# Head attention: probabilities x values three units at a time, with four probability buffers

### What is the reference?

```python
q = _w8a8_linear(x, wq, bq).reshape(B, N, H, D).transpose(0, 2, 1, 3)   # 32, 16 heads, 100, 16
k = (cond @ wk.T + bk).reshape(B, L, H, D).transpose(0, 2, 1, 3)        # L = 1444
v = (cond @ wv.T + bv).reshape(B, L, H, D).transpose(0, 2, 1, 3)
scores = jnp.einsum('bhnd,bhld->bhnl', q, k) * inv_sqrt_d + mask[:, None]
attn = jax.nn.softmax(scores, axis=-1)
o = jnp.einsum('bhnl,bhld->bhnd', attn, v)
return _w8a8_linear(o.transpose(0, 2, 1, 3).reshape(B, N, C), wo, bo)
```

### Which lines change?

Probabilities x values matmuls are issued after every third unit, for three units, in place of every second unit, for two. The probability buffers go from three to four; the two token buffers become one, which frees part of their memory. The key blocks move from units 2, 4, 6, 8, 10, 12 to 2, 4, 7, 9, 11, 13, and the value blocks from units 14, 16, 18, 20, 22, 24 to 15, 18, 19, 21, 24, 24. PRS is also what the waits of the exponentials count with.

```diff
--- before.py
+++ after.py
@@ -1129,10 +1129,10 @@
     KS = [k[:, 0:H * L].rearrange("p (h l) -> p h l", h=H) for k in KSF]
     V = [g.sb(f"values{u}", [P, CHUNKS, H, VW]) for u in range(2)]
     QS = [g.sb(f"hq_stack{u}", [STACK + MAXROWS, H, S], BF16) for u in range(2)]
-    PRS = 3
+    PRS = 4
     pr = [g.sb(f"probs{f}", [P, 2, HQ * S]) for f in range(PRS)]
     mk = [g.sb(f"hmask{u}", [S, L]) for u in range(2)]
-    xb = [g.sb(f"hx{u}", [S, D]) for u in range(2)]
+    xb = [g.sb("hx", [S, D])] * 2
     xo = [g.sb(f"hx_out{u}", [S, D]) for u in range(2)]
     oT = g.sb("hoT", [P, HQ * S])
     o = g.sb("ho", [S, D])
@@ -1169,12 +1169,12 @@
         end = CHUNKS if v < CHUNKS else UNITS
         left = len(maxes) - (len(MS) // 2 if v < CHUNKS else 0)
         SIDES[v] = [maxes.pop(0) for _ in range(left // (end - v))] + SIDES[v]
-    for x, v in zip(KEYS, (2, 4, 6, 8, 10, 12)):
+    for x, v in zip(KEYS, (2, 4, 7, 9, 11, 13)):
         SIDES[v].insert(0, x)
     SIDES[MAX_UNIT + 5].append(("rows", 0, 0))
 
     for s, x in enumerate(VALS):
-        SIDES[CHUNKS + 2 * s + 2].append(x)
+        SIDES[(15, 18, 19, 21, 24, 24)[s]].append(x)
     START = KEYS + VALS
     for step, v in enumerate(OUT_UNITS):
         SIDES[v].append(("out", step, -2))
@@ -1405,9 +1405,9 @@
 
             def weigh(b, u, v, prev):
 
-                if v and v % 2 == 0:
-                    values(b, u, v - 2, prev)
-                    values(b, u, v - 1, prev)
+                if v and v % 3 == 0:
+                    for n in (3, 2, 1):
+                        values(b, u, v - n, prev)
 
             def batch(b, u, masked, prev, order, base):
                 for v in range(UNITS):
```

### What does the profiler show before the change?

How to read it: one execution, slowest core, us unless ns; L and a number is a source line. 1 busy time by engine, 2 the same in 40 slices (tenths; PEclk the granted TensorE clock), 3 DMA queues, 4 the chain that set the end, 5 groups by cost and what they waited for, 6 DMA issues and landing times. The chain is left out here.

```text
span 3362.8 us, 79612 instructions
## 1 busy us (share of the span) xinstructions
PE 2946.6 (88%) x29357; PEld 1970.2 (59%) x29357; DVE 2004.2 (60%) x5803; ACT 1660.3 (49%) x2587; POOL 581.0 (17%) x650
## 2 busy tenths in 40 slices
PE   4789969884999996899999999999999999999537
PEld 3466646663666664466666666666666666666314
DVE  3577787773245355555656565656565656566376
ACT  2344434441334342355555555555555555555447
POOL 0000000000000001432323232323232323231000
PEclk7899989985999997999999999999999999999869
DMA  2554434421001002645453535353535353534201
GB/s 61 194 192 179 174 142 189 171 106 53 9 28 31 27 28 74 146 98 133 98 135 98 135 96 136 96 137 95 138 94 138 92 140 92 140 92 106 76 14 35
DMA packets 116608, 354.73 MB, mean 105 GB/s; under 512 B 11917, under 2 KB 43545, under 8 KB 108185
## 3 DMA queue, kind: packets, MB, share of 16 engines
q1 hardware_dynamic: 116376, 351.20, 37.2%
HBM read 142.22 MB, written 66.98 MB: 62 GB/s over the span
## 5 line engine op out<-in xcount | busy, mean ns | idle before, releaser
L1579 DVE TENSOR_REDUCE block_max<-front 100x1 f32<-100x512 f32 (+1 forms) x1536 | 958.4, 653 | 694.4 <-PE front L1349 690.4
L1507 ACT ACTIVATE probs<-hs 128x800 f32<-128x800 f32 (+1 forms) x768 | 619.9, 837 | 100.4 <-PE hs L1385 98.5
L1349 PE MATMUL front<-k_stack,hq_stack 96*100 96x512 bf16 (+1 forms) x1536 | 511.7, 377 | 19.7 <-DVE block_max L1579 13.5
L1385 PEld LDWEIGHTS hs<-hq_stack,k_stack 99*128 99x128 bf16 x6144 | 356.0, 98 | 104.7 <-ACT probs L1507 12.5
L1556 POOL TENSOR_TENSOR k_rest<-k_rest,k_parts 128x512 f32<-128x512 f32 (+1 forms) x192 | 211.5, 1101 | 1172.4 <-ACT k_parts L1488 1171.5
L1385 PE MATMUL hs<-hq_stack,k_stack 99*128 99x100 bf16 x6144 | 404.3, 207 | 3.3 <-ACT probs L1507 2.1
L1337 PE MATMUL front<-wvT,hctxT 128*128 128x256 f32 x1536 | 382.1, 392 | 5.1 <-ACT k_rest L1486 3.7
L1332 PE MATMUL front<-hctxT,wkT 128*128 128x512 f32 (+1 forms) x768 | 357.0, 589 | 20.3 <-DMA hctxT<-context_turned 16.2
L1401 PE MATMUL hacc<-probs,values 128*17 128x100 f32 x12288 | 345.9, 251 | 6.2 <-ACT probs L1507 5.6
L1401 PEld LDWEIGHTS hacc<-probs,values 128*17 128x17 f32 x12288 | 247.1, 97 | 164.7 <-issue 136.3
L1492 ACT ACTIVATE values<-front 128x512 f32<-128x512 f32 x192 | 114.5, 597 | 461.1 <-PE front L1337 461.1
(11 more groups left out here) (267 smaller groups left out, 3245.4 us busy)
## 6 DMA issues: line engine op xcount, KB each, us to landing
k_stack<-k_parts SPq DMA_DIRECT2D x384, 361.0 KB, 7.0
context_turned<-ctxT SPq DMA_DIRECT2D x32, 1444.0 KB, 5.5
hctxT<-context_turned SPq DMA_DIRECT2D x32, 1444.0 KB, 11.2
ctx<-in_ctx_dram SPq DMA_DIRECT2D x32, 1408.0 KB
mask<-in_mask_BxSxS_ff_dram SPq DMA_DIRECT2D x32, 564.1 KB
q_stacks<-q_stackT SPq DMA_DIRECT2D x32, 300.0 KB, 2.6
hq_stack<-q_stacks SPq DMA_DIRECT2D x64, 150.0 KB, 2.2
W<-in_L_ffn_w_dram SPq DMA_DIRECT2D x4, 1024.0 KB
```

The lines of the kernel that those rows point to most:

```text
L1349: last = pe.matmul(r[0:S, 0:m], QS[u][0:STACK, h, :], KS[u][0:STACK, h, c:c + m], start=True, stop=not masked)
L1385: last = pe.matmul(dst, KSF[u][:, c:c + P], QS[u][:, f * HH + h, :], start=True, stop=not masked)
L1507: act.activation(pr[v % PRS][0:WIDTH[j], :, :], sc[v % 2][0:WIDTH[j], :, 0:HQ * S], ACT.Exp).then_inc(e_done, 1)
L1579: dve.tensor_reduce(bmax[:, h, n:n + 1], r[0:S, 0:BLOCKS[n][1]], AX.X, ALU.max).then_inc(free[i % RING], 1)
```

### What were the times without the change?

| | |
|---|---|
| median of three runs | 3365.07 us (3362.05 to 3366.08) |
| the profiled execution's own time | 3364.57 us, span 3362.8 us |
| TensorE busy over the span | 2946.6 us (88%) |
| VectorE, ScalarE busy | 2004.2 us (60%), 1660.3 us (49%) |
| L1401 probabilities x values, TensorE | 345.9 us busy, 12288 records |
| L1385 scores, L1349 scores for the maxima | 404.3 us, 511.7 us |
| L1337 values, L1332 keys | 382.1 us, 357.0 us |

### Faster or slower?

The edit cost 0.96% of the run time.

The kernel with the change takes 3396.34 us (median of four runs, 3395.45 to 3397.88), against 3364.6 us for the kernel before (four runs, 3362.05 to 3366.08): a ratio of 1.0096, interval 1.0078 to 1.0113. It is 32 us slower.

What follows compares the result with a forecast made beforehand. The prediction took TensorE to set the pace in the heads stage: 3365 us, less 20 us for fewer probabilities x values groups, plus 2 us of new waiting for VectorE, gave 3347 us, range 3328 to 3364 us.

Steps and rivals of the forecast that it cites:

- What a group costs beyond its work, 0.16 us each, 20 us in all: Heads stage, TensorE: ramp 0.10 us plus 0.06 us before each group; 8 groups a batch instead of 12 save 20 us.
- The keys no longer sit in the same units as the groups, which evens out the first half: First half of a batch: moving key blocks away from groups was claimed to offset new waiting; no size given.
- the sign: Whole kernel: predicted faster by over 0.2% with chance 0.79, within 0.2% 0.12, slower 0.09.
- two places at 0.2 to 0.3 us: Units 16 and 17, and 22 and 23: six maxima in a row instead of four, 0.2 to 0.3 us new waiting each.
- 2 us of loss: Heads stage: net new waiting for VectorE's block maxima, after the keys' new places even out the first half.
- New waiting for VectorE, put at 2 us net, with 1.2 us a batch as the way to slower: Heads stage: TensorE waits for block maxima, 2 us net overall; in the slower case 1.2 us more in each of 32 batches.
- the counter-case: Thin units wait 1.2 us more a batch for maxima: 38 us lost against 20 won, 3383 us; slower had chance 0.09.
- Thin units at 16, 17, 22 and 23, at 0.2 to 0.3 us each: Unit pairs 16/17 and 22/23 without a long group: new waiting for VectorE, 0.2 to 0.3 us at each pair.
- The stretch read ahead of the forecast: Heads stage of the kernel before: TensorE busy 194.85 of 200 us at granted clock 1.00.
- Four probability buffers and one token buffer: Heads stage: fourth buffer keeps exponentials from waiting; single token buffer reloads after its last reader, off the path.

### Why was the prediction wrong?

The prediction was 3347 us, 18 us faster; measured were 3396.34 us, 32 us slower than before. The main cause: with groups of three, five of six key blocks stand in units without a probabilities x values group, and the third front slot behind such a block waits for ScalarE to empty its bank (1.51 us in a batch of 56.71 us, more than twice what the longer groups win). That alone takes the gain away: with block maxima over 128 columns only, which leaves hardly a wait for VectorE, these waits stay and the kernels with and without the change took 3283.5 and 3280.1 us. The rest of the 32 us comes only with VectorE at its full work: 0.38 us more a batch, and a fall of TensorE's clock, behind waits for VectorE, in 11 of 28 batches. With the same groups of three and only the key block moved from first to last in the five units, which shortens both kinds of waits, the kernel took 3349.0 us.

- **What a group costs beyond its work, 0.16 us each, 20 us in all: right.** A group of two took 0.81 us from its start to the next start, a group of three 1.16 us (2514.38 to 2515.54). A batch thus needs 8 x 1.16 = 9.3 us in place of 12 x 0.81 = 9.7 us; with the 0.06 us in front of each of the four groups that fell away, some 0.7 us a batch is won, over 20 us in 32. TensorE's busy time shows the larger part of it: 54.32 us in place of 54.81 us.
- **"The keys no longer sit in the same units as the groups, which evens out the first half": this step failed, and with it the sign.** It was booked as relief without a reading: two places at 0.2 to 0.3 us are 13 to 19 us in 32 batches, and the sum has 2 us of loss. The relief is there for VectorE (with groups of two in the new places, TensorE's idle time for it between 2100 and 3100 us was 9.9 us in place of 17.1 us), but the group beside a key block was also what hid ScalarE's eviction. That copy starts about 0.37 us after the block's matmuls and takes 0.69 us for 512 columns, while the two maxima slots and one unit's scores that now follow take 0.77 us (0.40 and 0.37); where the output projection comes third, there is only 0.49 us. The waits of one batch, read as excess between starts of TensorE, were 0.35, 0.26, 0.18, 0.53 and 0.19 us. The prediction looked at the front ring only as a matter between TensorE and VectorE.
- **New waiting for VectorE, put at 2 us net, with 1.2 us a batch as the way to slower: too small in the sum, too large in the counter-case.** The short maxima saved 2.78 us a batch with the change and 2.40 us without, so VectorE cost 0.38 us more a batch, some 12 us in 32. The 3383 us of the counter-case came near the measured time with a term three times too large; it had neither the key banks nor the clock. The groups of three themselves do press on VectorE: from 2100 to 3100 us, with the keys in the new places, TensorE's idle time for it was 9.9 us with groups of two and 25.1 us with groups of three; with the keys in the old places it was 17.1 us in the kernel before and 32.0 us with groups of three.
- **Thin units at 16, 17, 22 and 23, at 0.2 to 0.3 us each: one of the two places came.** Ahead of the row transpose in unit 17 TensorE stood idle for 0.22 us; at 22 and 23 it did not. A thin unit, put at about 0.9 us, took 0.77 us (0.37 and 0.40). The larger new waits are in the first half of a batch, where the keys are.
- **TensorE's clock: not thought of.** The stretch read ahead of the forecast had a granted clock of 1.00, and the forecast took it for given. After, waits of 0.34 and 0.59 us for VectorE in unit 5, behind another unit without a group, are followed in 11 batches by a granted clock of 0.50; such a batch takes 58.27 us in place of 56.71 us, 17 us over 11 batches. The Trainium skill, page "TensorE: Matmul & The Clock Gate", section "A second HAM failure mode: psum-queue depth-cycling", tells of a kernel whose many small idle times between groups, while it goes round its banks, make the clock go back and forth between its two levels; the trace agrees, with idle times of 0.34 and 0.59 us and eleven falls. Such idle times are not enough by themselves, though: with the two row transposes one unit later they were 0.51 and 0.59 us, and no batch fell.
- **Four probability buffers and one token buffer: no cost seen.** With both kept and only the groups put back to two, the kernel took 3370.9 us, and its added waits are those for a key block's bank.

The balance of a full-clock batch: some 0.7 us won by fewer groups, and 0.4 us because one group no longer stops for an exponential (before, one group of two took 1.18 us in place of 0.81 us for that); 1.5 us lost to key banks and 0.4 us to VectorE. That makes 0.8 us of loss, and 0.54 us was measured; the difference is not assigned. Left open is what decides which batches fall to the low clock. With the keys at their old units, unit 5 had the same length of 2.76 us, but 2 batches fell in place of 11. Moving the row transposes one unit on took all falls away and still left batches of 57.00 us and 3388.1 us in all. Not run were groups of three with every key block in a unit that has a group, and the new places of the value blocks by themselves.

### What carries over to other kernels?

When work is moved within an in-order engine's program, write down for each ring what now lies between a slot and the next use of its bank, for every reader of the ring and not only the busiest: here about 0.8 us of TensorE work stood against 1.06 us until ScalarE gave the bank back. A long group that costs some ramp can pay for itself as cover. Once groups are made fewer and longer, try the slots with the slowest return last in the units that have no group; here that alone turned 32 us of loss into 14 us of gain, and the waits for ScalarE and for VectorE both shrank.

### What did the runs show of the hardware?

TensorE's clock can fall inside a stage in which it is over 95% busy: in the kernel after, behind two idle times of 0.34 and 0.59 us among short matmuls, the granted clock was 0.50 for some 3.4 us, and a group of three took 2.06 us in place of 1.16 us. The same two idle times stand in the other 17 steady batches of that execution, which kept the full clock. The kernel before has one idle time of 0.59 us at the same place in every batch and no fall in 28 batches.
